# Splitting the transposed normalised rows in the tokenizer instead of in the mix of a ViT tower kernel

## What was changed

`mnT_sb` becomes two tiles, `mT_hi` and `mT_lo`. In the tokenizer ScalarE's copy out of PSUM writes the rounded half, and VectorE subtracts it from the same PSUM bank two turns later (`low_mnT`, turn 26). Two stores per chunk go to two scratch tensors. The mix loads both halves of both images straight into `m_hi` and `m_lo` (four loads for two), which wait for the gate matmuls that last read the buffer; the two `split` functions and the buffer `m32` (`piece`) are gone. TensorE waits for the loads. The MLP's three buffers of fetched rows are the same in both files.

```diff
@@ tokenizer
-        mnT_sb = sb(nc, ctx, "mnT_sb", [P, KD, CH])
+        mT_hi, mT_lo = (sb(nc, ctx, n, [P, KD, CH], F32R) for n in ("mT_hi", "mT_lo"))
...
-                      (NG - 1, st_mnT, mnT_ok, 2, mnT_sb[:, :, :], scratch["mnT"]))
+                      (NG - 1, st_mnT, mnT_lo_ok, 2, (pr.last_mnT[0], scratch["mT_hi"]), (pr.last_mnT[1], scratch["mT_lo"])))
...
             def keep_mnT(Q):
-                past(act, st_mnT, Q * 16)
+                past(act, st_mnT, Q * 32)
                 act.wait_ge(mn_turned, Q + 1)
                 for m in range(KD):
-                    nc.scalar.activation(mnT_sb[:, m, :], TR[2 + m][:, :], ACT.Copy).then_inc(mnT_ok, 1)
+                    nc.scalar.activation(mT_hi[:, m, :], TR[2 + m][:, :], ACT.Copy).then_inc(mnT_hi_ok, 1)
...
+            def low_mnT(Q):
+                past(dve, st_mnT, Q * 32)
+                for m in range(KD):
+                    dve.wait_ge(mnT_hi_ok, Q * 2 + m + 1)
+                    nc.vector.tensor_tensor(mT_lo[:, m, :], TR[2 + m][:, :], mT_hi[:, m, :].bitcast(F32),
+                                            ALU.subtract).then_inc(mnT_lo_ok, 1)
...
+                            if i == KEEP_MN + 2:
+                                low_mnT(M - 1)
...
+                if is_last(c):
+                    low_mnT(END - 1)
@@ start_mix
-            sp.dma_start(M["m32"][:, b], scratch["mnT"][b, 0]).then_inc(m_ld, 16)
+            for x in ("hi", "lo"):
+                sp.dma_start(M["m_" + x][:, 0, b].bitcast(F32), scratch["mT_" + x][b, 0]).then_inc(m_ld, 16)
...
-        nc.gpsimd.tensor_tensor(M["m_lo"][:, 0], M["m32"], M["m_hi"][:, 0].bitcast(F32), ALU.subtract).then_inc(lo_ok, 1)
...
-        nc.scalar.activation(M["m_hi"][:, 0], M["m32"], ACT.Copy).then_inc(hi_ok, 1)
...
-        pe.wait_ge(lo_ok, 1)
+        pe.wait_ge(m_ld, 64)
@@ mix
-            def load_m(c):
+            def load_m(c, h):
+                past(sp, gg, c * 4 - 4)
                 for b in range(2):
-                    sp.dma_start(m32[:, b], scratch["mnT"][b, c]).then_inc(m_ld, 16)
+                    for m, x in ((m_hi, "hi"), (m_lo, "lo")):
+                        sp.dma_start(m[:, h, b].bitcast(F32), scratch["mT_" + x][b, c]).then_inc(m_ld[h], 16)
...
-                    sp.wait_ge(lo_ok, c + 1)
-                    load_m(c + 1)
+                    load_m(c + 1, 1 - h)
...
-            def split(c, h):
-                act.wait_ge(m_ld, (c + 1) * 32)
-                nc.scalar.activation(m_hi[:, h], m32[:, :, :, :], ACT.Copy).then_inc(hi_ok, 1)
...
-            def split(c, h):
-                pool.wait_ge(hi_ok, c + 1)
-                nc.gpsimd.tensor_tensor(m_lo[:, h], m32[:, :, :, :], m_hi[:, h].bitcast(F32), ALU.subtract).then_inc(lo_ok, 1)
...
-                    pe.wait_ge(lo_ok, c + 1)
+                    pe.wait_ge(m_ld[h], (c - h) * 32 + 64)
```

More of the change, by code:

```diff
@@ L278, in load_x, with store @@
                 sp.dma_start(x32[h], ins["xT"][b, c]).then_inc(sem, 16)
-            def store(Q, b, c, sem, ready, count, tile, dram):
+            def store(Q, b, c, sem, ready, count, *pairs):
                 sp.wait_ge(ready, (Q + 1) * count)
-                sp.dma_start(dram[b, c], tile).then_inc(sem, 16)
-            stores = ((max(NG // 2, 6), st_h, hb_ok, TPC, h_sb[:, :, :], scratch["h"]),
-                      (max(NG * 5 // 8, 6), st_mn, mn_ok, TPC, mn_sb[:, :, :], scratch["mn"]),
-                      (NG - 1, st_mnT, mnT_ok, 2, mnT_sb[:, :, :], scratch["mnT"]))
+                for tile, dram in pairs:
+                    sp.dma_start(dram[b, c], tile).then_inc(sem, 16)
+            stores = ((max(NG // 2, 6), st_h, hb_ok, TPC, (h_sb[:, :, :], scratch["h"])),
+                      (max(NG * 5 // 8, 6), st_mn, mn_ok, TPC, (mn_sb[:, :, :], scratch["mn"])),
+                      (NG - 1, st_mnT, mnT_lo_ok, 2, (pr.last_mnT[0], scratch["mT_hi"]), (pr.last_mnT[1], scratch["mT_lo"])))
             def load_gate(c, M, g):
@@ L579, in turn_mn @@
             def turn_mn(Q):
-                past(pe, mnT_ok, Q * 2)
+                past(pe, mnT_lo_ok, Q * 2)
                 pe.wait_ge(mn_ok, (Q + 1) * TPC)
@@ L692, in start_mix @@
     nc, ins, D, KD, END = pr.nc, pr.ins, pr.D, pr.KD, pr.B * pr.NC
-    (ld, made, whi, wlo, m_ld, hi_ok, lo_ok, vv, gg) = (pr.sem(n) for n in (
-        "hw_ld", "hw_made", "hw_hi", "hw_lo", "mx_m_ld", "mx_hi_ok", "mx_lo_ok", "mx_vv", "mx_gg"))
+    (ld, made, whi, wlo, m_ld) = (pr.sem(n) for n in ("hw_ld", "hw_made", "hw_hi", "hw_lo", "mx_m_ld0"))
     head = D // pr.H
@@ L710, in _ @@
         sp.dma_start(W2["br"][:, :], ins["ffn_br"].partition_broadcast(P)).then_inc(ld, 16)
[L712 to L715, removed]
+        sp.wait_ge(pr.sem("mnT_lo_ok"), END * 2)
+        for x, tile in zip(("hi", "lo"), last_mnT):
+            sp.dma_start(scratch["mT_" + x][pr.B - 1, pr.NC - 1], tile).then_inc(pr.sem("st_mnT"), 16)
+        for n, count in (("st_h", 16), ("st_mn", 16), ("st_mnT", 32)):
+            sp.wait_ge(pr.sem(n), count * END)
     @block.gpsimd
@@ L849, in mix @@
     with ExitStack() as ctx:
-        m32, m_hi, m_lo, V, GB = (M[n] for n in ("m32", "m_hi", "m_lo", "V", "GB"))
+        m_hi, m_lo, V, GB = (M[n] for n in ("m_hi", "m_lo", "V", "GB"))
         og_hi, og_lo = (sb(nc, ctx, n, [P, 2, 2, KD, CH], F32R) for n in ("og_hi", "og_lo"))
@@ L959, in step @@
                     blend(c, 0)
-                if within(c, -1):
-                    split(c + 1, 1 - h)
                 if within(c):
@@ L1579, in build @@
         scratch = {n: nc.dram_tensor(f"scratch_{n}", (batches, NC, P) + s, F32, kind="Internal").ap() for n, s in (
-            ("h", (TPC, width)), ("mn", (TPC, width)), ("mnT", (KD, CH)))}
+            ("h", (TPC, width)), ("mn", (TPC, width)), ("mT_hi", (KD, CH)), ("mT_lo", (KD, CH)))}
         scratch["rows"] = nc.dram_tensor("scratch_rows", (batches, NC, TPC, P, 2 * width), F32, kind="Internal").ap()
@@ L1609, in build @@
         with ExitStack() as phase:
-            piece, late = sb(nc, phase, "piece", [P, 2 * TPC * width]), sb(nc, phase, "late", [P, 8 * CH])
-            M = {"m32": piece[:, :].rearrange("p (b k t) -> p b k t", b=2, k=KD),
-                 "V": banks[4:6], "GB": banks[6:8]}
+            late = sb(nc, phase, "late", [P, 8 * CH])
+            M = {"V": banks[4:6], "GB": banks[6:8]}
             M["m_hi"], M["m_lo"] = (halves[:, i * 2 * n:(i + 1) * 2 * n].rearrange(
```

22 lines of the change are left out of this document (10 added, 12 removed).

## The computation

```python
# tokenizer, per image
q, k, v = x @ Wq + bq, x @ Wk + bk, x @ Wv + bv
h = prelu((d_gamma * (q @ k.T)) @ v @ Wo + bo)
# attention: 8 heads, softmax over the 2 images, shared by all tokens
mn = layernorm(h) * gamma + beta
g = sigmoid(mn @ Wg + bg)
o = einsum('sth,tlhc->slhc', softmax(q_mn . k_mn), mn @ Wv) * g
h = h + o @ Wo + bo
# MLP on the 2047 rows of highest weight w of each image
xn = layernorm(h);  y = (gelu(xn @ w1 + b1) @ w2 + b2) * w;  out = xn + h (+ y on the chosen rows)
```

## The kernel as it stood

| what | value |
|---|---|
| median of 3 runs | 2136.6 us (2135.91 to 2140.72) |
| profiled execution: its time, and its span in the trace | 2136.93 us, 2135.2 us |
| TensorE busy | 1996.1 us (93%) |
| VectorE busy | 1249.0 us (58%) |
| ScalarE busy | 701.7 us (33%) |
| GpSimd busy | 466.7 us (22%) |
| mean granted TensorE clock | 0.964 |
| DMA | 245.77 MB, mean 115 GB/s |

### One profiled run, no edit

How to read it: one execution, slowest core, us unless ns; L and a number is a source line. 1 busy time by engine, 2 the same in 40 slices (tenths; PEclk the granted TensorE clock), 3 DMA queues, 4 the chain that set the end, 5 groups by cost and what they waited for, 6 DMA issues and landing times.

```text
span 2135.2 us, 27500 instructions
## 1 busy us (share of the span) xinstructions
PE 1996.1 (93%) x9540; PEld 1649.1 (77%) x9540; DVE 1249.0 (58%) x2185; ACT 701.7 (33%) x1131; POOL 466.7 (22%) x561
## 2 busy tenths in 40 slices
PE   7999999999999999999999999999999888508998
PEld 6888888878888878888888788888878777407897
DVE  4656465564655547655656465564553488866644
ACT  4422222222222227222222222222232467704443
POOL 3302020220202106202102020220221466422332
PEclk8999999999999999999999999999999888759999
DMA  4232333324333233333243333324333366512110
GB/s 136 89 103 98 125 115 112 130 73 152 109 118 128 79 111 126 109 118 128 80 148 109 109 113 113 128 78 139 112 125 136 122 232 227 209 48 64 57 63 30
DMA packets 84529, 245.77 MB, mean 115 GB/s; under 512 B 11456, under 2 KB 23744, under 8 KB 84416
## 3 DMA queue, kind: packets, MB, share of 16 engines
q1 hardware_dynamic: 80320, 231.78, 31.8%
q0 software_dynamic: 4096, 12.59, 1.9%
HBM read 189.81 MB, written 54.53 MB: 114 GB/s over the span
## 4 chain that ended last, share of the span: by engine, by line
PE 81%; DVE 6%; issue 5%; ACT 3%; DMA 2%; POOL 2%; SPq 1%; DVEq 0%; ACTq 0%; POOLq 0%
PE bank L629 33%; PE bank L644 33%; PE bank L1522 4%; PE bank L1542 4%; PE bank L679 3%; DMA piece<-scratch_mnT 1%; PE bank L601 1%; DVE scrap L1018 1%; PE bank L767 1%; PE bank L575 1%; PE bank L585 1%; DVE vf L468 0%; ACT room L933 0%; POOL rstd L1087 0%; PE bank L614 0%
## 5 line engine op out<-in xcount | busy, mean ns | idle before, releaser
L493 DVE SCALAR_TENSOR_TENSOR work<-bank,d_col,gate 128x512 f32<-128x512 f32 x512 | 384.1, 751 | 601.3 <-PE bank L644 586.9
L644 PE MATMUL bank<-x_hi,kt 128*128 128x512 f32 x2048 | 724.7, 396 | 3.5 <-DVE work L493 3.4
L392 ACT ACTIVATE p_hi<-work 128x512 fp32r<-128x512 f32 x512 | 324.3, 633 | 1069.3 <-PE bank L629 1037.1
L644 PEld LDWEIGHTS bank<-x_hi,kt 128*128 128x128 f32 x2048 | 384.3, 188 | 93.2 <-DVE work L493 5.1
L629 PE MATMUL bank<-p_hi,v_hi 128*128 128x512 f32 x1024 | 407.0, 397 | 0.5 <-ACT yT L354 0.5
L629 PE MATMUL bank<-p_hi,v_lo 128*128 128x512 f32 x1024 | 404.3, 395 | 0.0
L629 PE MATMUL bank<-p_lo,v_hi 128*128 128x512 f32 x1024 | 403.4, 394 | 0.0
L644 PE MATMUL bank<-x_lo,kt 128*128 128x512 f32 x1024 | 400.6, 391 | 0.0
L481 DVE TENSOR_TENSOR p_lo<-work,p_hi 128x512 fp32r<-128x512 f32 x512 | 367.9, 719 | 28.8 <-ACT p_hi L392 28.6
L534 POOL TENSOR_SCALAR spread<-mv 128x4 f32<-128x4 f32 x16 | 4.9, 308 | 1128.7 <-DVE mv L445 1128.7
L629 PEld LDWEIGHTS bank<-p_hi,v_hi 128*128 128x128 f32 x1024 | 192.3, 188 | 51.3 <-DVE p_lo L481 5.3
(11 more groups left out here) (222 smaller groups left out, 2382.5 us busy)
## 6 DMA issues: line engine op xcount, KB each, us to landing
gate<-in_gateT SPq DMA_DIRECT2D x256, 512.0 KB, 3.5
work<-in_xT SPq DMA_DIRECT2D x32, 512.0 KB, 4.0
scratch_rows<-room SPq DMA_DIRECT2D x16, 1024.0 KB, 4.5
scratch_h<-work SPq DMA_DIRECT2D x16, 512.0 KB, 3.0
scratch_mn<-mn_sb SPq DMA_DIRECT2D x16, 512.0 KB, 6.8
scratch_mnT<-mnT_sb SPq DMA_DIRECT2D x16, 512.0 KB, 3.0
gate<-scratch_mn SPq DMA_DIRECT2D x16, 512.0 KB, 4.2
piece<-scratch_mnT SPq DMA_DIRECT2D x16, 512.0 KB, 6.9
```

The source lines that it names most:

```text
L392: nc.scalar.activation(p_hi[:, i % 2, :], p32[:, i % RP, :], ACT.Copy).then_inc(hi_done, 1)
L493: nc.vector.scalar_tensor_tensor(p32[:, i % RP, :], S[i % 2][:, :], d_col[:, i:i + 1], gate[:, g % RG, j, :], ALU.add, ALU.mult).then_inc( ...
L644: mm = pe.matmul(S[i % 2][:, :], w, x, start=n == 1, stop=n == 3 * KD)
```

## Measured

The edit saved 1.4% of the run time.

The changed kernel takes 2108.45 us (median of 4 runs, 2105.73 to 2109.46); the kernel before took 2137.59 us beside it (4 runs). By the medians it is 29.1 us shorter, against 29.4 predicted. The ratio of the single runs is 0.9857, 95% interval 0.9844 to 0.9869 (the quotient of the two medians, 0.9864, lies inside it). The profiled execution has a span of 2105.6 us (before 2135.2).

The account below looks back on a forecast made before the run. The mix was taken as bound by the late load of mnT into a single buffer and the split behind it. Savings of 14.8 (opening) plus 14.6 (steps 3 to 6) make 29.4 us, from 2136.6 to 2107.2 us; range 2099 to 2120.

Parts of the forecast that it names:

- The witness: Mix step (one chunk) 7, without mnT load or split, takes 19.81 us; claimed to show the length of changed steps.
- Steps 3 to 6, 14.6 us: Mix: without L926, its wait, L1071 and the block on L994, these four fall from 93.83 to 79.24 us.
- Opening, 14.8 us: Mix steps 0 to 2: TensorE's gap and slow clock go, step 3 begins 14.8 us earlier, 0.6 from an earlier start.
- Tokenizer, nothing: Tokenizer: two added VectorE subtractions per chunk and the extra store cost zero; without cover at most 22 us.
- Added transfers, nothing: Mix: four 512 KB loads per step instead of two fit, landing 4 us before TensorE needs them; cost nothing.
- rival A: Mix: DMA sets the pace at about 295 GB/s, 21.4 us a step; 2116.6 us, 13 in 100.
- The lock rule: VectorE with two SBUF inputs and GpSimd reading SBUF exclude each other; the tokenizer's one-SBUF-input subtraction is never blocked.
- B: Mix opening gains less because the first loads land late; 22.6 us saved, 2114 us, 10 in 100.
- E: Slower: the SP queue stays at 224 GB/s in the mix, +23 us, 2160 us; 4 in 100.
- F: Nothing changes, within 0.2%: the wait on the mix's load hid another that takes its place; 3 in 100.
- C: Mix: GpSimd's L1079 falls on VectorE's L994, 8 us over six steps; 2115 us, 10 in 100.
- D: Mix steps become shorter than step 7, 18.3 us; 2100 us, 9 in 100.

Follow-up runs that it names:

- Experiment 5: Changed kernel with VectorE's route sums of image 1 moved behind the next step's residual add of image 1; 2088.91 us.
- experiment 1: Kernel before with a second raw mnT tile, its load issued a step earlier, the split kept in the mix; 2122.54 us.
- experiments 6: Kernel before with two raw mnT tiles, plus the load of chunk 1 put ahead of the MLP's weight loads; 2119.98 us.
- experiment 3: Changed kernel plus an idle GpSimd subtraction of 128x2048 on a tile nobody else uses, where L1071 stood; 2110.62 us.
- experiments 2: Tokenizer of the change with the mix of before, which loads and splits only the high half; 2133.43 us.
- 7: Kernel before plus the tokenizer's two VectorE subtractions per chunk, written to a spare tile, nothing more stored or loaded; 2134.41 us.
- experiment 4: Changed kernel with the high halves loaded a second time into a tile nobody reads; 2108.95 us.
- experiment 8: Changed kernel with the high halves loaded three times, two of them to a tile nobody reads; 2117.15 us.
- 11: Changed kernel with the route sums moved, plus the idle GpSimd subtraction of 128x2048 in every step; 2107.13 us.
- experiment 10: Kernel before with two raw mnT tiles and the split kept, plus the route sums moved behind the residual add; 2121.58 us.

## Afterwards

### Why the prediction was right, step by step

*The witness.* It held. Steps 3 to 6 came to the length of step 7 and follow its chain. Experiment 5 confirms the reading of that chain as a closed loop: taking one member out shortened each step by 3 us.

*Steps 3 to 6, 14.6 us.* 13.2 measured, by the steps. The term was 1.4 too large. The four steps agree with step 7 up to the mix L992, 14.5 us in. From there to the next residual add step 7 needs 5.25 us (1837.89 to 1843.14 in the earlier trace rows) and step 6 5.31, but steps 3, 4 and 5 need 6.09, 5.49 and 5.65; in step 3, 0.58 of it is a wait of VectorE for nothing shown. Steps 3 to 5 run in the program's loop over chunks, 6 and 7 are written out behind it. Whether that is the cause was not tried, and experiment 1 speaks against it as a rule: its steps 3 to 6 take 20.19, 20.21, 20.12 and 20.11 us.

*Why they were long.* The prediction lists three removals and takes them together. Experiment 1 separates them: the wait for the single raw tile was all of it. L926 and L1071 with its block on L994 cost nothing more that the sum of steps 3 to 6 shows (80.6 us both ways).

*Opening, 14.8 us.* Step 3 begins 17.2 us earlier. Of these, 2.8 us were there when TensorE made its first value matmul (1647.38 instead of 1650.19), of which 0.6 is the predicted hand-over (in before VectorE made wg_lo until 1650.09; in the changed kernel the weights' low halves are long done and the gap is gone). The opening proper is 14.4 shorter (79.3 less 64.9) against 14.2 predicted without the hand-over. But 1.0 of the 14.4 is the scatter of the first stretch, so what the prediction's mechanism gave is nearer 13.4. The walk held link by link: 5.61 us for 24 matmuls (5.6), 2.87 for a projection (2.86), step 2 of 20.94 us (20.7). By the differences between single executions, the second raw tile gives 3.0 of the 14.4 (with the 1.0 of scatter in it), the early load 2.6, GpSimd's lock 2.4. The remaining 6.4 lies between experiments 6 and 3, so it is what the real split costs beyond the idle operation; 4.0 of it is in step 2, with the route sum shown above. The other 2.4 was not taken apart. The prediction had looked only at the lock on L994 in step 0.

*Tokenizer, nothing.* Right on the cost: the window of the earlier trace rows reads in the changed kernel:

```profile
1500.00:1510.00 10.00, 10.00 (x44) 8.08 (x43) 8.63 (x19) 1.90 (x3) 1.21 (x2) 1.00 0.29 92
```

TensorE is busy for the whole of it, and experiments 2 and 7 are not slower than before. What was missed is a gain of some 2 to 4 us there, of which the 2.0 us that TensorE waits for VectorE's stall are seen. That the sum is closer than its terms is luck: in the profiled executions the steps fall 1.4 short and 0.8 is lost behind the mix, while 2.2 us more than the hand-over come ahead of it and the opening gains 0.2 more than forecast.

*Added transfers, nothing.* Right: experiment 4 took a sixth more for 0.5 us. The price of rival A was too high, since its full rate was read off a window of 347 GB/s; experiment 8 sustains 406. The start of about 1 us for a transfer, an estimate there, was read off no row; with it the forecast of 4 us to spare came out. The Trainium skill, "Perfetto Trace Analysis", section "Engine Utilization", says that a single active core can go above 358 GB/s, up to about 435 by its 16 DMA engines; the window agrees with that order of size.

*The lock rule.* Where L1071's like ran, a VectorE subtraction or a route sum (both with two inputs in SBUF) was held to its end. That agrees with the Trainium skill, "SBUF — State Buffer", section "Who interferes with whom". But the rule says who blocks, not what it costs; in steps 3 to 6 the cost was 0 in experiment 3 and 3.1 us a step in 11. Its other half, that the new subtraction in the tokenizer is never blocked, is untested: the 32 of the changed kernel take 0.68 to 0.69 us each, but none runs beside a GpSimd instruction.

*Rivals.* A fell with experiments 4 and 8, B with the unbroken 24.7 us of TensorE, E and F with the result. C, the lock moving, was there in kind: L1079 falls on two route sums in each step, as it did in the witness, so it adds nothing. D did not come by itself; the reordering of experiment 5 brought more than it promised.

*After the mix.* Step 8 begins 30.4 us earlier (1812.76 instead of 1843.14) and the span is 29.6 shorter, so 0.8 us were given back behind it.

### What to carry to other kernels

When a pipeline stage lacks one kind of work in its last repetition, that repetition measures the loop without it, here to 0.4 us a step. A busy share or a blocked instruction is no cost until one looks at what stands behind it in its queue: the same GpSimd operation cost nothing ahead of a wait, and 3.1 of its 3.6 us ahead of a residual add. And when a change frees an engine, write down the new closed loop at once and ask for each member if it has to be in it; here four route sums did not, and moving them was worth two thirds as much again as the change.

### What the runs showed of the hardware

- VectorE stood once for 5.1 to 5.4 us at 1212 to 1215 us, and TensorE 1.8 to 2.1 us for it, in all six profiled executions with the tokenizer of before. In none of the eight programs with two more VectorE instructions a chunk there did TensorE wait at that place.
- A route sum of 0.43 us took 4.71 us beside a GpSimd subtraction of 4.80 us, and 3.70 beside one of 3.60: each ended 0.3 us behind GpSimd's, so VectorE was held for the rest of the other's instruction.
- Transfers held 406 GB/s over 84 us, with share 1.04 and several operations of 512 KB queued.
- With TensorE busy without a break its granted clock was 1.00 in the steps of experiment 5; in the changed kernel, where it stands now and then, steps show 0.91 to 1.00. Not every stand lowers it: a step of experiment 10 shows 1.00 with TensorE busy 17.5 of 21.2 us, one of 11 shows 1.00 with 17.5 of 20.1.
